# Expert weights of one transformer layer: block turns over 32 neighbouring columns, and the second weight loaded in rows of 1 KB

### What is the reference?

```python
h = jnp.take(W, x, axis=0)
h = h + attn(layernorm(h))                      # softmax(q k^T + mask) v, three times, then out_w
# expert part; M = 256 tokens, H = 256, E = 8, N = 1024, all float32
mid = jnp.einsum('amh,ehn->aemn', layernorm(h), w1)
out = jnp.einsum('aemn,enh->amh', mid, w2)
h = h + out
```

### What was edited?

A turn now reads `w1b[:, r, :, 32k:32k+32]`: of each of the eight row blocks in a partition, 32 neighbouring columns (a run of 128 bytes), in place of every eighth column of the whole partition. A turned slice k thus holds columns 256i + 32k + j at partition 32i + j, in place of 256i + 8j + k. The second weight must have its rows in the same places: partition 32i+j, slot k now holds row 256i + 32k + j of w2, so a partition takes eight separate rows of 1 KB, where it took one run of 8 KB. It is loaded as four DMAs of 32 partitions, and the waits count 64 in place of 16.

```diff
         def load_second(eng, e, landed):
-            eng.dma_start(w2b[:, e % 2], w2[e].rearrange("(p k) m -> p k m", k=8)).then_inc(landed, 16)
+            for i in range(4):
+                eng.dma_start(w2b[32 * i:32 * i + 32, e % 2],
+                              w2[e].rearrange("(i k j) m -> i j k m", i=4, k=8)[i]).then_inc(landed, 16)
...
-                flat = w1b[:, r].rearrange("p b n -> p (b n)")
                 for k in range(2 * part, 2 * part + 2):
-                    last = dve.transpose(w1T[:, r, k, :], flat[:, k::8])
+                    last = dve.transpose(w1T[:, r, k, :], w1b[:, r, :, 32 * k:32 * k + 32])
...
                     if e < 2:
-                        pe.wait_ge(w_second[r], 16)
+                        pe.wait_ge(w_second[r], 64)
                     else:
-                        pe.wait_ge(w2_loaded[r], 16 * (e // 2))
+                        pe.wait_ge(w2_loaded[r], 64 * (e // 2))
```

### Where does the old version spend its time?

How to read it: one execution, slowest core, us unless ns; L and a number is a source line. 1 busy time by engine, 2 the same in 40 slices (tenths; PEclk the granted TensorE clock), 3 DMA queues, 4 the chain that set the end, 5 groups by cost and what they waited for, 6 DMA issues and landing times.

```text
span 856.8 us, 17002 instructions
## 1 busy us (share of the span) xinstructions
PE 814.8 (95%) x6018; PEld 416.7 (49%) x6018; DVE 730.6 (85%) x1392; ACT 549.2 (64%) x1120; POOL 256.8 (30%) x485
## 2 busy tenths in 40 slices
PE   2989988999999999999999999999999999999978
PEld 2766764444444444444444444444444444444446
DVE  3567649889999999999999999999999999898345
ACT  1224313677777778777777778777777777777631
POOL 7722002133334433343323333242323222222100
PEclk9999998899999999999999999999999999999989
DMA  9987998545774567655674467545674467430012
GB/s 237 266 262 222 252 212 183 68 68 85 100 111 78 85 95 109 87 89 82 100 107 81 83 93 113 84 85 88 101 97 74 75 104 109 72 56 9 7 37 86
DMA packets 53691, 93.21 MB, mean 109 GB/s; under 512 B 13652, under 2 KB 39528, under 8 KB 50280
## 3 DMA queue, kind: packets, MB, share of 16 engines
q1 hardware_dynamic: 47592, 73.26, 51.4%
q0 software_dynamic: 3552, 14.68, 6.1%
q10 hardware_dynamic: 2464, 4.19, 1.9%
HBM read 70.53 MB, written 18.87 MB: 104 GB/s over the span
## 4 chain that ended last, share of the span: by engine, by line
PE 82%; DMA 7%; DVE 4%; POOL 3%; ACT 2%; issue 1%; SPq 1%; DVEq 0%; ACTq 0%; POOLq 0%
PE ps L1004 24%; PE ps L989 23%; PE ps L973 22%; PE ps L976 5%; PE ps L1040 4%; DMA work<-in_L_ffn_w 3%; POOL h L527 2%; PE ps L961 2%; DMA qst<-mrow 2%; DMA vst<-v_ones 1%; PE ps L1088 1%; ACT work L683 1%; PE ps L1013 1%; DVE mx L790 1%; DMA v_ones<-vt 1%
## 5 line engine op out<-in xcount | busy, mean ns | idle before, releaser
L683 ACT ACTIVATE work<-ps 128x512 f32<-128x512 f32 (+1 forms) x960 | 477.5, 555 | 151.7 <-PE ps L989 134.0
L790 DVE TENSOR_REDUCE mx<-ps 128x1 f32<-128x512 f32 (+3 forms) x912 | 535.9, 650 | 25.3 <-PE ps L976 15.9
L973 PE MATMUL ps<-kst,qst 96*128 96x512 bf16 (+3 forms) x1152 | 324.0, 331 | 6.5 <-DVE mx L790 3.5
L989 PE MATMUL ps<-qst,kst 99*128 99x512 bf16 (+3 forms) x1152 | 306.6, 328 | 5.3 <-DMA qst<-mrow 3.6
L1004 PE MATMUL ps<-work,vst 128*32 128x512 f32 (+3 forms) x2304 | 220.8, 493 | 0.7 <-POOL work L584 0.7
L584 POOL TENSOR_SCALAR_AFFINE_SELECT work<-work 128x512 f32<-128x512 f32 x192 | 124.4, 648 | 235.7 <-ACT work L683 233.8
L973 PEld LDWEIGHTS ps<-kst,qst 96*128 96x128 bf16 x1152 | 113.1, 98 | 103.4 <-DVE mx L790 48.5
L989 PEld LDWEIGHTS ps<-qst,kst 99*128 99x128 bf16 x1152 | 99.8, 97 | 130.2 <-ACT work L683 51.7
L976 PE MATMUL ps<-mask_r,mask_l 128*128 128x128 bf16 x768 | 149.1, 222 | 0.0
L1004 PEld LDWEIGHTS ps<-work,vst 128*32 128x32 f32 x2304 | 57.6, 109 | 103.9 <-ACT work L683 49.2
L976 PEld LDWEIGHTS ps<-mask_r,mask_l 128*128 128x128 bf16 x768 | 76.2, 99 | 31.2 <-issue 1.1
(11 more groups left out here) (85 smaller groups left out, 421.1 us busy)
## 6 DMA issues: line engine op xcount, KB each, us to landing
qst<-q_parts SPq DMA_DIRECT2D x144, 128.0 KB, 6.3
kst<-k_parts SPq DMA_DIRECT2D x144, 128.0 KB, 7.0
vst<-v_ones SPq DMA_DIRECT2D x24, 512.0 KB, 10.9
work<-in_L_ffn_w POOLq DMA_DIRECT2D x24, 256.0 KB, 6.8
work<-in_L_ffn_w POOLq DMA_DIRECT2D x6, 1024.0 KB, 9.4
q_parts<-qT SPq DMA_DIRECT2D x64, 96.0 KB, 2.0
v_ones<-vt SPq DMA_DIRECT2D x16, 256.0 KB, 5.7
q_parts<-qst SPq DMA_DIRECT2D x16, 192.0 KB, 6.9
```

Of the source, the lines that this page charges most:

```text
L683: act.activation(dst, src, ACT.Exp).then_inc(key_used, 1)
L790: dve.tensor_reduce(mx[:, heads[0]:heads[-1] + 1, i, half], src, AX.X, ALU.max).then_inc(nat_used, 1)
L973: last = pe.matmul(o, qst[0:KS, s.u, q0:q0 + P], kst[0:KS, s.u, S * a + k0:S * a + k0 + w], start=True, stop=not diag)
L989: last = pe.matmul(ps[:, ST_BANK + unit % ST_RING, x_h * w:(x_h + 1) * w], kst[0:KM, s.u, S * a + P * j:S * a + P * (j + 1)], qst[0:KM, s. ...
```

### How fast was the old version?

| | before |
|---|---|
| median of three runs | 862.5 us |
| profiled execution | 858.89 us |
| span in the profile | 856.8 us |
| TensorE matmul busy | 814.8 us (95%) |
| VectorE busy | 730.6 us (85%) |
| ScalarE busy | 549.2 us (64%) |
| GpSimd busy | 256.8 us (30%) |
| line 781 (turns of w1), VectorE | 35.6 us in 64 instructions |
| line 961 (products of the weights), TensorE | 63.0 us in 256 instructions |
| bytes moved by DMA | 93.21 MB |

### What was expected?

The prediction took the chain of the front, the first 150 us or so, to decide any gain or loss. Its terms summed as 862.5 - 2.0 (turns) + 0 (loads) = 860.5 us, range 853 to 868.

### What happened to the run time?

Change in run time: +1.8%.

The kernel after took 876.9 us (875.2 to 878.5) where the kernel before took 861.1, now the median of four runs: ratio 1.0184, interval 1.0158 to 1.0210. It is slower by 15.8 us. The profiled execution took 878.54 us with a span of 876.4; the span before was 856.8. The first attention score that uses the turned maxima (the first `key_scores`) starts at 152.16 us before and at 171.87 us after, so the 19.6 us between the two spans arise in the front.

The account below looks back on a forecast made before the run.

Parts of the forecast that it names:

- the landing of the second weight: Front, second weight's loads: last quarter lands between 0.9 us earlier and 1.7 us later than the single load; counted 0.
- the first weight's pieces were already runs of 1 KB: Front, weight loads: same bytes move, and the first weight already comes in 1 KB runs; no cost counted.
- TensorE waits for these loads only a few times: Front, TensorE's weight products: few waits for the second weight's loads, so 0 counted for their landing.
- the turns would become shorter: Front, VectorE: a turn falls from 610 ns to an estimated 356, 16 us of busy time over 64 turns.
- about 2.0 us of it would come off the end: Front's chain of waits: most of the turns' saving is slack, about 2.0 us shortens the kernel.
- the eight turns counted: Front's chain of waits: eight turns with 4.38 us lie on the path, the basis for the 2.0 us gain.
- The strongest way to a slower kernel: Front, second weights: quarters queue, all eight 1.7 us late and waited for, 13.8 us, about 874 us; slower by over 1%: 0.11.

### Why was the prediction wrong?

The forecast was 860.5 us within 853 to 868; the kernel took 876.9 us where the kernel before took 861.1, 1.84% slower (interval 1.58 to 2.10%). The main cause is the shape of the second weight's new load. Four DMAs of 32 partitions each take more of the DMA engines than DMAs over 128 partitions (3.6 against 2.8 us of all 16 engines per MB beside like traffic of SyncE's queue, at the same row length), in a front where these engines are busy most of the time (0.64 to 1.08 in stretches of 20 us up to 160 us) and TensorE waits for these weights. With the same 1 KB rows and the same four issues, but each DMA over all 128 partitions, the kernel took 867.5 us: by the ratios to the kernel before, 1.0184 and 1.0087, the narrow pieces account for about 8.4 us of the 15.8. The rest is what rows of 1 KB cost, and perhaps the number of issues.

The step that failed is the size given to the landing of the second weight. The forecast let the last quarter land between 0.9 us earlier and 1.7 us later than the single load, from the landing times of a 256 KB piece and of a 1 MB load, and counted 0. Measured from the start of its issue, the second weight of expert 1 was multiplied after 23.3 us where it had been 14.5, that of expert 3 after 11.5 where it had been 8.4, and that of expert 5 after 12.3 where it had been 9.3; with the new turns and the old load the three were 14.6, 10.2 and 9.2 us. TensorE's product of expert 1 began at 39.86 us where it had begun at 29.39. The landing time of one piece did not show this, since the quarters share the DMA engines with one another and with the rest: of the pieces of the second weight that GpSimd's queue carried, all of 256 KB, the narrow ones landed after 9.6 us and the wide ones after 8.1 (medians), neither near a quarter of the 9.4 us of the 1 MB load.

That the first weight's pieces were already runs of 1 KB was right, and reassured for the wrong reason. On GpSimd's queue DMAs of such rows over 128 partitions take 2.8 us of the DMA engines per MB, and the 8 KB rows of the kernel before 2.7, so the length of a run does not set the speed there; but the first weight's pieces are also narrow, and the change made the second weight like them. With the new turns and the old 8 KB rows in four narrow quarters the kernel took 868.1 us, 0.69% above the kernel before.

Rows of 1 KB do cost something, in another way. With them alone, in one DMA over 128 partitions, the kernel took 867.2 us, 0.51% above before (interval 0.20 to 0.82%). At the start ScalarE's queue carries the awaited second weight of expert 1 and shares the DMA engines with GpSimd's queue. From 24 to 28 us it moved 0.95 MB with 8 KB rows and 0.52 MB with 1 KB rows, and the product of expert 1 began at 36.62 us in place of 29.89. A MB of that queue took 3.6 us of the DMA engines in place of 3.0. The cause named for the smaller share, packets an eighth as long, is argued from the counts and was not isolated. Narrow pieces and short rows together cost more than the sum of each alone (1.84% against 0.69 and 0.51%).

The forecast had nothing on ScalarE's queue, which carries the second weights of experts 0 and 1. With the second weights of experts 0 and 1 alone in the new form the kernel took 870.3 us, 1.03% above before, and with those of experts 2 to 7 alone 867.5 us, 0.76% above. That TensorE waits for these loads only a few times was right, four in the profile. What made them dear is that each of them lies on the chain: what follows, projection, copy, split and turn, is what lets GpSimd issue the next loads. In the profile of the kernel after the products of experts 1, 3 and 5 began 10.5, 12.4 and 15.0 us late, so no part of the delay was made up in between.

That the turns would become shorter was right, and the size nearly so: 412 ns against an estimate of 356, from 610, or 12.6 us of VectorE's time in place of 16. That about 2.0 us of it would come off the end was not borne out. With the new turns and the old load the kernel took 861.6 us against 861.2 (interval of the ratio 0.9981 to 1.0015). The first weights of expert 4 were issued 0.8 us earlier than before, but TensorE got the load issued right behind them at 58.15 us, where it had been 57.20. The chain before also held 0.87 us of turns, from 44.79 us on, that the eight turns counted left out.

The strongest way to a slower kernel that was named, all eight loads late by three issues, gave 874 us, near the measured time but by another route. Four issues against one, both over 128 partitions in 1 KB rows, took 867.5 and 867.2 us, which the intervals do not tell apart.

### What carries over to other kernels?

Before a load is cut into pieces, look at how many partitions each piece reaches: here pieces cut along the free axis, with all 128 partitions in each, cost less than pieces of 32. Compare the pieces by DMA time per MB beside like traffic, not by the landing time of one. Ask of a faster engine what the next step waits for; here the shorter turns were bought with a slower load, and it was the load that the product waited for. Where two queues share the DMA engines, look at which of them an awaited load loses time to: here it got less of them with shorter packets than the traffic beside it, though that the packets were the cause was not isolated.

### What did the hardware show that was not expected?

TensorE ran slowly after each of the four waits for a weight in the kernel after (3.1 to 5.2 us idle), which made the waits dearer. The stretches of the kernel after that follow the four waits (us, then busy time of each engine with its count, granted clock, DMA share, GB/s):

```profile
39.80:43.60 3.80, 3.74 (x9) 2.92 (x10) 2.82 (x10) 0.00 (x0) 3.74 (x2) 0.50 1.02 198
69.60:73.00 3.40, 3.37 (x9) 2.78 (x10) 0.00 (x0) 0.00 (x0) 0.00 (x0) 0.56 1.04 256
99.90:103.50 3.60, 3.52 (x9) 2.87 (x10) 0.00 (x0) 0.00 (x0) 0.00 (x0) 0.53 1.05 254
131.50:135.30 3.80, 3.71 (x10) 2.75 (x11) 0.00 (x0) 0.00 (x0) 0.00 (x0) 0.50 0.99 295
```

The granted clock there is 0.50 to 0.56, the lower of its levels (1.2 GHz) for all or nearly all of the stretch. The kernel before has this once, at 57.1 us after a wait of 3.1 us; at 29.3 and 85.0 us, after waits of 0.5 and 1.1 us, its clock is 1.00, and the same eight matmuls take 1.99 us in place of some 3.6:

```profile
29.30:31.30 2.00, 1.91 (x9) 1.66 (x10) 0.92 (x2) 0.24 (x1) 0.85 (x3) 1.00 1.07 229
57.10:60.60 3.50, 3.40 (x9) 2.82 (x10) 0.00 (x0) 0.00 (x0) 0.00 (x0) 0.56 1.06 285
85.00:87.00 2.00, 2.00 (x9) 1.79 (x10) 0.80 (x2) 0.00 (x0) 0.26 (x1) 1.00 1.12 346
```

Over the front the products of the weights kept TensorE busy for 68.6 us in place of 63.0.

In these runs the issue of short rows also held ScalarE. The four issues of the second weight of expert 1 took ScalarE's queue 4.77 us in 1 KB rows and 1.90 us in 8 KB rows, both in narrow quarters, and ScalarE's own work started at 21.45 us in place of 18.20:

```profile
16.58 4.77 ACTq L387 DMA_DIRECT2D work<-in_L_ffn_w  x4
21.45 1.28 ACT L643 ACT_TABLE_LOAD   x1 [21.45 <-issue]
```

```profile
16.21 1.90 ACTq L387 DMA_DIRECT2D work<-in_L_ffn_w  x4
18.20 1.28 ACT L643 ACT_TABLE_LOAD   x1 [18.20 <-issue]
```

The first of the two is the kernel after, the second the one with four quarters of 8 KB rows. With 1 KB rows in four DMAs over 128 partitions the same four issues took 3.04 us. In all three the product of expert 1 waited last for its DMA; how much of the delay of ScalarE's work the end feels was not tried.
